# Four 64 by 64 tile positions in the projections, 64-row transposes, and moved VectorE work

## The edit

Every projection is cut into four tile positions (64 input rows by 64 pixels), in the order of the two diagonals, so it has twice the matmuls with half the stationary columns each. The transposes of the last 16 units of p2 and of all of z13 and p3 are cut into two halves of 64 pixels, which go to two banks; these units then use both banks, so a transpose waits for the copy of the unit just before it. The transposed copy has three buffers there, and ScalarE makes the copy of unit u + 2 ahead of the sigmoid of unit u. Nine thirds of the z3 statistics move to the last 9 units of p2, the other fifteen go to two of every three steps of z12. VectorE multiplies 8 more units of z12 (10, 13, ..., 31) by the inverse deviation. The first two z3 chunks are loaded ahead of z12's first, and the order of the other loads shifts.

```diff
@@ -282,6 +282,8 @@
         MIX_STATS = {GN_STATS + 1: 13, GN_STATS + 2: 22, GN_STATS + 3: MIXSLOTS - 1}
 
         BY_DVE = [UNITS_SET + e for e in (6, 7)]
+        SCALED_BY_DVE = [UNITS_SET + e for e in range(10, UNITS_SET, 3)]
+        Z3_FIRST = 9
 
 
         last_p2 = CHUNKS_SET - 1
@@ -298,7 +300,7 @@
 
         def by_pool(unit):
 
-            return set_of(unit) in (P2, Z12) and unit not in BY_DVE
+            return set_of(unit) in (P2, Z12) and unit not in BY_DVE + SCALED_BY_DVE
 
         def shifts(unit):
 
@@ -350,6 +352,16 @@
 
             kt, i = unit // (UNITS_SET // 2), unit % (UNITS_SET // 2) * 2 * UNIT
             return view(A, kt * C * HALF + i, [[UNIT, 2], [HALF, C], [1, UNIT]])
+
+        def by_halves(unit):
+
+            return unit >= UNITS_SET // 2 and set_of(unit) != Z12
+
+        def turned_ap(unit):
+
+            if unit < UNITS_SET // 2:
+                return aT[unit % 2]
+            return (*aT, Z[:, 3 * NPX:3 * NPX + UNIT * TILE] if set_of(unit) == P2 else g5_out[2])[unit % 3]
 
         def unit_ap(unit, dims):
             return view(S[slot_of[chunk_of(unit)]], unit % CHUNK_UNITS * UNIT * TILE, dims)
@@ -426,11 +438,11 @@
                 sp.wait_ge(st_Z, 32 * len(X_Z))
                 sp.wait_ge(st_B, 32 * len(X_B))
                 for k in range(2):
+                    load_z3(k)
+                for k in range(CHUNKS_SET):
                     load(CHUNKS_SET + k)
-                for k in range(CHUNKS_SET):
-                    load_z3(k)
-                    if 2 + k < CHUNKS_SET:
-                        load(CHUNKS_SET + 2 + k)
+                    if 2 <= k:
+                        load_z3(k)
                 for n in range(2 * CHUNKS_SET, 4 * CHUNKS_SET):
                     load(n)
 
@@ -535,10 +547,21 @@
                 def turn(unit):
 
                     scaled(pe, unit)
-                    wait(pe, evac, unit - 1)
                     x = unit_ap(unit, [[1, UNIT * TILE]])
+                    if not by_halves(unit):
+                        wait(pe, evac, unit if unit == UNITS_SET else unit - 1)
+                        for t in range(UNIT):
+                            ins = pe.transpose(bank[unit % 2][:, t * P:(t + 1) * P], x[:, t * TILE:(t + 1) * TILE], ident)
+                        ins.then_inc(turned, 1)
+                        return
+                    wait(pe, evac, unit)
                     for t in range(UNIT):
-                        ins = pe.transpose(bank[unit % 2][:, t * P:(t + 1) * P], x[:, t * TILE:(t + 1) * TILE], ident)
+                        for px in range(2):
+                            half_px = slice(px * C, (px + 1) * C)
+                            o = bank[px][:, t * C:(t + 1) * C]
+                            if set_of(unit) == Z13:
+                                o = view(bank[px], t * COLS, [[P, 2], [1, COLS]])
+                            ins = pe.transpose(o, x[half_px, t * TILE:(t + 1) * TILE], ident[half_px, half_px])
                     ins.then_inc(turned, 1)
 
                 def project(unit):
@@ -549,11 +572,11 @@
 
                     wait(pe, lin_r if unit < UNITS_SET // 2 else gated, free)
                     for t in range(UNIT):
-                        for h in range(2):
-                            half_rows = slice(h * C, (h + 1) * C)
-                            x = aT[unit % 2][half_rows, t * P:(t + 1) * P]
+                        for h, px in ((0, 0), (1, 1), (0, 1), (1, 0)):
+                            half_rows, half_px = slice(h * C, (h + 1) * C), slice(px * C, (px + 1) * C)
+                            x = turned_ap(unit)[half_rows, t * P + px * C:t * P + (px + 1) * C]
                             w = view(W_OF[s][half_rows, :], h * C, [[TILE, 2], [1, C]])
-                            o = ps[:, at + h * BANK + t * P:at + h * BANK + (t + 1) * P]
+                            o = ps[half_px, at + h * BANK + t * P:at + h * BANK + (t + 1) * P]
                             ins = pe.matmul(o, x, w, start=True, stop=True)
                     ins.then_inc(proj, 1)
 
@@ -564,11 +587,11 @@
                     pe.wait_ge(evac, UNITS_SET + 8 * (wb + 1))
                     pe.wait_ge(gated, free)
                     for t in range(2):
-                        for h in range(2):
-                            half_rows, parts = slice(h * C, (h + 1) * C), 3 - h
-                            x = zT[wb % 2][half_rows, (m + t) * P:(m + t + 1) * P]
+                        for h, px in ((0, 0), (1, 1), (0, 1), (1, 0)):
+                            half_rows, half_px, parts = slice(h * C, (h + 1) * C), slice(px * C, (px + 1) * C), 3 - h
+                            x = zT[wb % 2][half_rows, (m + t) * P + px * C:(m + t) * P + (px + 1) * C]
                             w = view(W_OF[Z12][half_rows, :], h * C, [[TILE, parts], [1, C]])
-                            o = ps[:, at + h * BANK + t * Z12_TILE:][:, 0:parts * C]
+                            o = ps[half_px, at + h * BANK + t * Z12_TILE:][:, 0:parts * C]
                             ins = pe.matmul(o, x, w, start=True, stop=True)
                     ins.then_inc(proj, 1)
 
@@ -698,16 +721,22 @@
 
                         dst = view(zT[wb % 2], e * UNIT * M, [[P, COLS], [M, UNIT], [1, M]])
                         src = view(bank[unit % 2], 0, [[1, COLS], [P, UNIT], [COLS, M]])
+                    elif not by_halves(unit):
+                        dst, src = turned_ap(unit), bank[unit % 2]
+                        if unit >= 2:
+                            act.wait_ge(proj, unit - 1)
                     else:
-                        dst, src = aT[unit % 2], bank[unit % 2]
+                        dst = view(turned_ap(unit), 0, [[P, UNIT], [C, 2], [1, C]])
+                        src = view(ps, 0, [[C, UNIT], [BANK, 2], [1, C]])
                         if s == Z13:
 
-                            dst = view(dst, 0, [[COLS, UNIT], [P, M], [1, COLS]])
-                            src = view(src, 0, [[P, UNIT], [COLS, M], [1, COLS]])
-                        if unit % UNITS_SET >= 2 or s == P3:
-                            act.wait_ge(proj, slots_of(unit - 2) + 1)
-                        elif s == Z13:
-                            act.wait_ge(g5_st[unit % 2], 16 * g5_stores(unit % 2))
+                            dst, src = turned_ap(unit), view(ps, 0, [[BANK, 2], [1, 2 * P]])
+                        if s == Z13 and unit % UNITS_SET < 3:
+                            act.wait_ge(g5_st[unit % 3], 16 * g5_stores(unit % 3))
+                        else:
+                            act.wait_ge(proj, max(slots_of(unit - 3) + 1, UNITS_SET // 2))
+                        if unit == UNITS_SET // 2:
+                            act.wait_ge(st_Z, 32 * len(X_Z))
                     act.activation(dst, src, ACT.Copy).then_inc(evac, 1)
 
                 def sigmoid(g):
@@ -798,11 +827,11 @@
                         copy_turned(half + m - MIXSLOTS + 2)
 
                 for u in range(half, UNITS_SET):
+                    copy_turned(u + 2)
                     if u == half + 2:
                         act.wait_ge(gn_var, 2)
                         act.activation(t_a, t_b, ACT.Sqrt).then_inc(gn_root, 1)
                     sigmoid(u)
-                    copy_turned(u + 2)
                 for e in range(2, 8):
                     copy_turned(UNITS_SET + e)
                 for wb in range(WB // 2):
@@ -821,9 +850,9 @@
                     act.wait_ge(tri, g + 1)
                     act.activation(group_ap(g), group_sums(g), ACT.Copy).then_inc(z_1, 1)
                 for u in range(Z13 * UNITS_SET, 4 * UNITS_SET):
-                    sigmoid(slots_of(u))
                     if u + 2 < 4 * UNITS_SET:
                         copy_turned(u + 2)
+                    sigmoid(slots_of(u))
 
                 for g in range(NTRI):
                     act.wait_ge(*((z_less, g + 1) if g < LATE_GROUPS else (z_2, g + 1)))
@@ -904,6 +933,12 @@
                                               view(tuples[k % 2], 1, [[1, 2], [3, RUNS]]))
                         if k == CHUNKS_SET - 1:
                             ins.then_inc(s3_var, 1)
+
+                def z3_third(n):
+
+                    k, third = n // 3, n % 3
+                    if k < CHUNKS_SET:
+                        z3_stats(k, range((0, 12, 22)[third], (12, 22, RUNS)[third], 2))
 
                 def z3_norm():
                     dve.wait_ge(s3_root, 1)
@@ -1078,15 +1113,18 @@
                         dve.wait_ge(norm_r, 1)
                     if u >= UNITS_SET - len(BY_DVE):
                         scale(BY_DVE[u - UNITS_SET + len(BY_DVE)])
+                    if u >= UNITS_SET - Z3_FIRST:
+                        z3_third(u - UNITS_SET + Z3_FIRST)
                     gate(u)
 
 
                 for wb in range(WB // 2):
                     for e in range(8):
+                        if UNITS_SET + 8 * (wb + 1) + e in SCALED_BY_DVE:
```

(6 more changed lines are left out.)

## The program it belongs to

```python
x = x + window_mix(_gn(x))               # 16x16 linear map inside 4x4 windows
z1 = _gn(x)
a, b_, c = _ln(z1), _ln(z2), _ln(z3)     # over the 64 channels, each with weight and bias
z12 = _lin(a, l1) * sigmoid(_lin(a, g1))
z13 = _lin(a, l2) * sigmoid(_lin(a, g2))
p2  = _lin(b_, l3) * sigmoid(_lin(b_, g3))
p3  = _lin(c, l4) * sigmoid(_lin(c, g4))
t1 = einsum('bikc,bkjc->bijc', p2, z12)
t2 = einsum('bikc,bjkc->bjic', p3, z13)
z = elu(sigmoid(_lin(a, g5)) * _lin(_ln(t1 + t2), l5))
return x + z
```

## Where the time went without the edit

| | |
|---|---|
| median time | 494.64 us (491.68 to 496.69) |
| profiled execution | 493.08 us; span of its slowest core 491.3 us |
| spans of the 8 cores | 479.0 to 491.3 us |
| PE busy | 410.8 us (84%), 3472 instructions |
| PEld busy | 320.2 us (65%) |
| DVE busy | 369.0 us (75%) |
| ACT busy | 276.3 us (56%) |
| POOL busy | 272.8 us (56%) |
| chain that ended last | PE 51%, DMA 13%, DVE 12%, POOL 12%, ACT 5% |
| projections L557 in that chain | 18% of the span |
| transposes L541 in that chain | 12% of the span |

### Profiler output for the unedited kernel

One profiled execution on the slowest core, in us unless ns is written; L12 is line 12 of the kernel. 1 busy time (PEld: TensorE's weight loads), 2 busy tenths in 40 slices (PEclk: granted clock), 3 DMA queues, 4 the chain that ended last, 5 costly groups with the idle time before them and its releaser, 6 DMA issues.

```text
span 491.3 us, 9664 instructions; the slowest of 8 cores (479.0 to 491.3 us)
## 1 busy us (share of the span) xinstructions
PE 410.8 (84%) x3472; PEld 320.2 (65%) x3472; DVE 369.0 (75%) x942; ACT 276.3 (56%) x574; POOL 272.8 (56%) x246
## 2 busy tenths in 40 slices
PE   0687754897999699898989899999999998992893
PEld 0266644332333588677768899888888887992892
DVE  2888887786999864797866620599999984799795
ACT  1055562274667666776657533666666664233694
POOL 0699592150516549949997000468777740760397
PEclk9997796698999789999989899999999998997898
DMA  8969993099999627289994100444444405507835
GB/s 226 329 239 295 342 337 131 0 262 324 289 310 295 231 64 281 96 267 316 338 322 165 44 0 1 161 133 149 163 173 173 158 17 105 155 0 179 250 141 202
DMA packets 48598, 94.12 MB, mean 192 GB/s; under 512 B 18724, under 2 KB 35494, under 8 KB 40872
## 3 DMA queue, kind: packets, MB, share of 16 engines
q1 hardware_dynamic: 27304, 72.54, 45.5%
q10 hardware_dynamic: 21248, 20.97, 13.4%
HBM read 68.34 MB, written 25.17 MB: 190 GB/s over the span
## 4 chain that ended last, share of the span: by engine, by line
PE 51%; DMA 13%; DVE 12%; POOL 12%; ACT 5%; issue 4%; SPq 1%; ACTq 1%; POOLq 0%; DVEq 0%
PE ps L557 18%; PE ps L541 12%; PE ps L582 8%; DVE arena L873 6%; PE ps L572 6%; DMA arena<-z 4%; DMA arena<-x 4%; PE ps L627 3%; POOL arena L492 3%; POOL arena L471 3%; POOL arena L468 3%; POOL arena L520 2%; DMA arena<-x_cols 2%; DMA arena<-matrices 2%; DMA x_rows<-arena 1%
## 5 line engine op out<-in xcount | busy, mean ns | idle before, releaser
L468 POOL TENSOR_TENSOR arena<-arena 128x512 f32<-128x512 f32 x126 | 145.1, 1167 | 163.4 <-DVE arena L891 83.0
L557 PE MATMUL ps<-arena 64*128 64x128 f32 x1536 | 116.9, 295 | 1.1 <-ACT arena L711 1.1
L557 PEld LDWEIGHTS ps<-arena 64*128 64x128 f32 x1536 | 98.2, 196 | 17.9 <-issue 16.1
L541 PE MATMUL ps<-arena 128*128 128x128 f32 x512 | 87.7, 298 | 19.4 <-ACT arena L711 13.2
L936 DVE TENSOR_TENSOR arena<-ps,arena 128x512 f32<-128x512 f32 x80 | 55.0, 688 | 50.5 <-ACT arena L719 49.8
L719 ACT ACTIVATE arena<-ps 128x512 f32<-128x512 f32 x96 | 57.4, 598 | 63.0 <-PE ps L557 50.6
L541 PEld LDWEIGHTS ps<-arena 128*128 128x128 f32 x512 | 57.7, 148 | 40.3 <-issue 22.1
L711 ACT ACTIVATE arena<-ps 128x512 f32<-128x512 f32 x128 | 75.8, 595 | 6.9 <-PE ps L541 6.5
L471 POOL TENSOR_TENSOR arena<-arena 128x512 f32<-128x512 f32 x62 | 66.7, 1076 | 4.9
L627 PE MATMUL ps<-arena 128*128 128x512 f32 x128 | 63.4, 640 | 6.7 <-ACT arena L783 6.4
L873 DVE BATCH_NORM_STATS2 arena<-arena 128x6 f32<-128x128 f32 x256 | 54.0, 279 | 14.9 <-DMA arena<-z 14.8
(11 more groups left out here) (116 smaller groups left out, 399.5 us busy)
## 6 DMA issues: line engine op xcount, KB each, us to landing
arena<-z SPq DMA_DIRECT2D x24, 1024.0 KB, 7.5
arena<-x SPq DMA_DIRECT2D x16, 1024.0 KB, 20.5
x_cols<-arena ACTq DMA_DIRECT2D x16, 512.0 KB, 4.5
x_rows<-arena ACTq DMA_DIRECT2D x16, 512.0 KB, 6.5
arena<-x_cols SPq DMA_DIRECT2D x8, 1024.0 KB, 8.2
arena<-x_rows SPq DMA_DIRECT2D x8, 1024.0 KB, 5.1
sg_d<-arena ACTq DMA_DIRECT2D x16, 256.0 KB, 7.8
arena<-x_cols SPq DMA_DIRECT2D x16, 256.0 KB, 6.0
```

The lines of the kernel that those rows point to most:

```text
L468: pool.tensor_tensor(x, x, factor_ap(unit, shift_p, shift_3, shift_x), ALU.add).then_inc(shifted, 1)
L541: ins = pe.transpose(bank[unit % 2][:, t * P:(t + 1) * P], x[:, t * TILE:(t + 1) * TILE], ident)
L557: ins = pe.matmul(o, x, w, start=True, stop=True)
```

## A guess before measuring

TensorE was taken to set the pace in z13 and p3, with VectorE the next limit at 103 us. The terms were 494.6 - 4 (z13, p3) - 6 (z12) + 1.5 (p2's tail) = 486 us, range 476 to 500 us.

## On the chip

Slower: a run takes 3.9% more time than it did.

The changed kernel takes 512.85 us (509.69 to 516.93, 4 runs) against 493.97 us before: ratio 1.0391, 95% interval 1.0332 to 1.0449. It is slower by 19 us where 8 us of gain were forecast. Some executions of every kernel fall in a slower state, so the ratios here compare the fast ones of both kernels, while the times are medians of all.

The account below looks back on a forecast made before the run.

Parts of the forecast that it names:

- In z12 ... I give back 6 us: In z12: earlier loads, nine thirds of statistics gone and GpSimd relieved of eight scales save 6 us.
- The tail of p2 pays ... 1.5 us: End of p2: nine thirds beside gates make VectorE 1.96 us a unit against 1.68; z12 starts some 1.5 us later.
- I estimate 1.5 us a unit for TensorE: In z13 and p3: shorter load time and transposes bring TensorE's unit from 1.68 us to 1.5 us.
- A gain of 4 us, however fast TensorE gets: In z13 and p3: VectorE, at 1.63 us a unit while it scales, allows 103 us for 107, gaining 4 us.
- one load after another at 1.9 us a unit: Rival: serial weight loads with fixed cost add 14 us over 64 units, p2 3 us; about 505 us; chance of slower 0.20.

## Looking back

### Why the prediction was wrong

**The main cause.** The changed kernel took 512.9 us against 494.0 us because VectorE multiplies eight units of z12 itself. With these eight scales given back to GpSimd, and nothing else, it took 498.4 us, and z12 went from 83.3 to 69.3 us. It isn't VectorE's load: on one core it was idle for 27 us in z12, waiting for ScalarE's sigmoids. It is the place of the scales in its order. The scale of a unit stands in the very step in which TensorE wants to transpose that unit, behind the gates of the step before, which wait for TensorE's own projection and ScalarE's sigmoid. So each scale puts a round trip through three engines into TensorE's order: eight waits of transposes for scales, 11.1 us on one core, against 0.8 us without them. TensorE's idle time between the first and the last projection of z12 rose from 4.7 to 13.5 us (median over the cores), the granted clock over the stage fell from 0.99 to 0.93, and the late transposes also free the load buffers late: the queue of loads waited 79 us for z12's transposes on that core, 63 us with the scales back on GpSimd, and GpSimd waited 16.8 us for z12's chunks, 1.3 us with the scales back on it. The same scales, issued a step earlier by VectorE, were not run, so that their place rather than their work is the cause is read from these waits.

**"In z12 ... I give back 6 us": the step that failed.** I priced the stage by each engine's sum of work (62 us for TensorE), counted eight scales less on GpSimd as a relief and put TensorE's wait for them at nothing; it cost 14 us. GpSimd ran ahead of TensorE; VectorE ran behind it. The 6 us were not there to be had either: before the change TensorE was idle for only 4.7 us between the stage's first and last projection, and with the scales on GpSimd, projections at two positions and whole transposes in p2 (478.9 us in all) it was idle there for 0.1 us, and z12 still took 67.9 us, 2.8 less than before. The moved statistics and loads did bring a part: with the scales on GpSimd, z12 takes 69.3 us with them and 72.8 us without. That is 3.5 us of the 6, and it doesn't show in the total (498.4 and 497.6 us). Next to the scales they cost 5 us instead (78.5 us without them), one of the visible waits being 5.0 us of VectorE for a z3 chunk, with TensorE held for 3.1 us behind it. So the price of the scales depends on them: 5.7 us in z12 with statistics and loads in the old order (72.8 to 78.5), 14.0 us with them moved. Why the two together cost more than each alone wasn't separated.

**"The tail of p2 pays ... 1.5 us": wrong cause and too small.** That the nine thirds of the z3 statistics lengthen VectorE's units doesn't set this stage: it lost 7.3 us, and with all nine thirds moved back it still took 53.3 us. About half is the loss of double buffering: each unit's 64-row transposes fill both PSUM banks, so a transpose waits for the copy of the unit just before, which after the window mix stands behind ScalarE's last mix pieces. The first projection came 7.2 us after the mix instead of 3.7, and GpSimd's first z12 unit 4.2 us late. With whole transposes in that stage alone, the stage took 49.2 us and the kernel 504.3 us. The change had put this wait in plain sight and I priced only the transposes' length. What holds the other half wasn't settled: the stage stays at 49 to 50 us both with four positions and with two. In both of these the nine thirds were still there; whole transposes without them were not run, so they may be a part of it. The time from the last projection of p2 to the first of z12 was 5.9 us with the thirds and 4.6 us without (median of the cores).

**"I estimate 1.5 us a unit for TensorE": right in direction.** It is 1.43 us in an undisturbed unit, 1.68 before. It comes from the 64-row transposes alone: four whole ones took 0.59 us up to the projection, eight halves take 0.40 us. The four positions took some of it back. With the 64-row transposes kept and the projections at two positions, TensorE needed 0.27 us for the transposes and 0.97 us for the projection, and units followed after 1.25 and 1.42 us in turn, 1.34 us in the mean, until VectorE fell behind. The Trainium skill, "TensorEngine Tiling (Array Packing)", section "Key Properties", says that different tiles can load weights and multiply in parallel. The trace is in keeping with it, with 32 matmul records of 279 ns mean inside 1.10 us, but two positions do the same work with 16 in 1.14 us.

**"A gain of 4 us, however fast TensorE gets": right number by luck, wrong reason.** z13 and p3 gained 4.8 us, because TensorE stopped again and again, not because VectorE needed 103 us. With projections at two positions and the 64-row transposes kept, the stage took 92.5 us, a gain of 14.8 us. I added the mean lengths of its two records, 0.944 + 0.688 = 1.63 us. The records overlap: in that kernel the scale starts at 354.82 us and lasts 0.94 us, the gate starts at 355.68, the next scale at 356.28. The period is 1.46 us, and 64 of them are 93 us. That is VectorE's true limit: TensorE, which could start a unit after 1.25 us there, keeps to it.

**What took the other 10 us there: four positions.** They double the projection's records, and TensorE stops in the middle of them, where the kernel gives it nothing to wait for. The times of the stops say that it runs out of instructions. In z13 and p3 the changed kernel has 3 to 5 holes of over 0.6 us inside a projection on each core, 4.6 us in all (median over the cores); the kernel with two positions has none on seven cores and one of 0.7 us on the eighth; before there was none. On most cores they come after the same records (28 of 32 in one projection, 12 and 16 in later ones), and all 37 of the 8 cores, the one that each has in p2's second half included, end 2.2 to 2.7 us after a transfer of the instruction queue begins. The queue has 47 transfers to bring where it had 28; why single ones come too late (behind the 1 MB loads, or asked for too late) wasn't tested. The Trainium skill, "Runtime: NRT & Kernel Launch", section "Instruction fetch mechanics", has blocks of 16 KiB fetched ahead, their cost "mostly hidden". Here the blocks are 16 KB too, but with four positions the cost wasn't hidden. The holes account for 4.6 of the 10 us. The units that took longer than 1.43 us exceed it by 10.9 us in all (median of the cores), and with 64 units of 1.43 us that is the whole stage. On one core the projection after a hole took 1.94 us instead of 1.10, at a lower granted clock. But the clock is not the main part of the rest: on four cores it stayed at full speed through the whole stage, and the long units still added 9.0 to 10.9 us there. How the rest divides between shorter stops and waits for VectorE and ScalarE wasn't separated.

**The rival named, one load after another at 1.9 us a unit,** is not what happened: 32 loads take 0.86 us, and the unit got shorter. It had a price near the outcome (505 us) for a reason that the trace refutes.

### What to carry to other kernels

Before work moves to an engine with idle time, look where in that engine's order it lands: an operation that another engine waits for must not stand behind operations that wait for that same engine. Issuing it a step or more ahead may help; that was not run here. Doubling the number of matmuls is not free when their time stays the same: count instruction transfers beside the data loads. And take an engine's limit from the interval between starts in a timeline, not from the sum of mean lengths.

### What the runs showed of the hardware

- TensorE can stop for up to 2.7 us inside a run of matmuls, shown as "issue", and go on 2.2 to 2.7 us after an instruction transfer of 16 KB begins. One such transfer covers some 125 float32 matmul records with their weight loads: the holes of one core lie 1861, 624 and 1124 records apart, near 15, 5 and 9 times 125, and kernels with 5840, 3792 and 3472 records have 47, 31 and 28 transfers.
- After such a hole the same 32 records took 1.94 us on one core instead of 1.10 us. In p2's second half the granted clock was 0.81 of full speed on the changed kernel and 0.93 before, 0.86 with whole transposes (medians of the cores; a mean of stretches at 2.4 and at 1.2 GHz).
- A projection at four positions of 64 by 64 takes 1.03 us up to the next transposes. At two positions of 64 by 128 it took 1.09 us next to whole transposes and 0.97 us next to 64-row ones, where nothing held it: four positions brought no gain.
- Eight float32 transposes of 64 rows and 64 moving columns take 0.40 us up to a projection at four positions, 0.27 us up to one at two, where four of 128 by 128 took 0.59 us.
- Neighbouring VectorE records overlap by about 0.08 us, so that lengths of 0.94 and 0.68 us repeat every 1.46 us.
